# Graph convolution and expert layer: TensorE's gather code as loops of four steps

**Profile.** The page is one execution under the profiler, slowest core; times in us unless marked ns, Lnnn a source line. Parts: engine busy times, 40 slices in busy tenths (PEclk is TensorE's granted clock), DMA queues, the critical chain, the costliest instruction groups (busy, mean ns, idle before and its releaser), DMA issues. The chain is left out here.

```text
span 3363.2 us, 41466 instructions
## 1 busy us (share of the span) xinstructions
PE 2179.5 (65%) x11862; PEld 1883.6 (56%) x11863; DVE 1473.8 (44%) x3911; ACT 542.7 (16%) x979; POOL 1604.5 (48%) x1607
## 2 busy tenths in 40 slices
PE   2000566776677657767767765577910798989996
PEld 1000444675467547646747755567900686878885
DVE  7549666415641551362262111156441343434543
ACT  0073300120011001101101100033223121212221
POOL 1761266666666666666676676611047112111113
PEclk7555677888788879878878866687555898989998
DMA  7113343465456436636745533348024122221211
GB/s 197 41 33 108 100 113 111 137 206 146 111 146 198 143 105 200 183 108 174 205 112 172 172 93 91 91 127 252 8 100 156 61 64 85 78 70 55 79 63 31
DMA packets 231200, 397.31 MB, mean 118 GB/s; under 512 B 34882, under 2 KB 135905, under 8 KB 230860
## 3 DMA queue, kind: packets, MB, share of 16 engines
q0 software_dynamic: 76448, 200.97, 20.3%
q1 hardware_dynamic: 136940, 161.54, 16.8%
q10 hardware_dynamic: 17600, 32.15, 2.5%
HBM read 301.55 MB, written 101.29 MB: 120 GB/s over the span
## 5 line engine op out<-in xcount | busy, mean ns | idle before, releaser
L600 POOL DMA_INDIRECT arena<-z_table,arena x1228 | 1217.1, 991 | 713.3 <-issue 337.3
L1508 PE MATMUL bank<-arena 128*128 128x128 f32 x4912 | 828.0, 326 | 251.4 <-issue 221.4
L1508 PEld LDWEIGHTS bank<-arena 128*128 128x128 f32 x4912 | 774.8, 238 | 327.3 <-issue 281.1
L1104 DVE TENSOR_TENSOR nodes<-nodes,bank 128x256 f32 x307 | 129.0, 420 | 1092.7 <-remote 789.1
L667 POOL DMA_INDIRECT out<-arena x128 | 125.6, 981 | 618.2 <-DVE arena L1396 576.5
L1535 PE MATMUL bank<-arena 128*128 128x128 f32 (+1 forms) x1960 | 294.4, 300 | 81.4 <-issue 55.9
L1660 PE MATMUL bank<-arena 128*128 128x256 f32 (+1 forms) x1472 | 329.7, 384 | 24.4 <-issue 17.3
L1518 PE MATMUL bank<-arena 128*128 128x490 bf16 x528 | 186.4, 456 | 230.9 <-DVE arena L1115 168.2
L1672 PE MATMUL bank<-arena 128*128 128x256 f32 (+1 forms) x1472 | 326.0, 379 | 0.0
L1535 PEld LDWEIGHTS bank<-arena 128*128 128x128 f32 x1960 | 269.7, 214 | 91.7 <-issue 74.1
L1660 PEld LDWEIGHTS bank<-arena 128*128 128x128 f32 x1472 | 282.3, 196 | 65.4 <-issue 26.9
(11 more groups left out here) (271 smaller groups left out, 1899.8 us busy)
## 6 DMA issues: line engine op xcount, KB each, us to landing
arena<-z_table SPq DMA_DIRECT2D x120, 512.0 KB
xs<-zeros ACTq DMA_DIRECT2D x122, 257.0 KB
arena<-xs SPq DMA_DIRECT2D x43, 514.0 KB
arena<-z_table,arena POOLq DMA_INDIRECT x1228
arena<-in_L_ffn_w SPq DMA_DIRECT2D x16, 1024.0 KB, 9.2
z_table<-nodes SPq DMA_DIRECT2D x14, 896.0 KB, 7.4
arena<-in_x SPq DMA_DIRECT2D x97, 128.0 KB, 2.1
nodes<-in_x SPq DMA_DIRECT2D x12, 896.0 KB, 10.1
```

The source lines that it names most:

```text
L600: nc.gpsimd.indirect_dma_start(gath[:, slot, t, :], None, z_table, bass.IndirectOffsetOnAxis(ap=src_idx[:, tile_at:tile_at + 1], axis=0)). ...
L1104: nc.vector.tensor_tensor(where, where, agg_bank[step % AB][:, 0:D].rearrange("p (k c) -> p k c", k=KD), ALU.add).then_inc(S["agg_added"], 1)
L1508: last = nc.tensor.matmul(agg_bank[j][:, k * P:(k + 1) * P], gath[:, slot, t, k * P:(k + 1) * P], sel[:, step % SR, t, :], start=(t == 0), ...
```

**Timings so far.**

| what | before |
|---|---|
| median of 3 runs | 3313.66 us (3310.75 to 3362.82) |
| profiled execution, its own time | 3364.99 us, span 3363.2 us |
| TensorE busy | 2179.5 us (65%) |
| VectorE busy | 1473.8 us (44%) |
| GpSimd busy | 1604.5 us (48%) |
| ScalarE busy | 542.7 us (16%) |
| instruction queue q8 | 111 packets, 1.82 MB |

**Reference program.**

```python
x = x + gnn(layernorm(x))          # x: 12500 x 256 f32, 200000 edges (src, dst), dst sorted
#   gnn: deg = segment_sum(w, col) + 2;  dinv = rsqrt(deg);  xw = mems2 @ W
#        out = segment_sum(dinv[row]*w*dinv[col] * xw[row], col) + 2*dinv*dinv*xw
#        (7 further edges go from the nearest rows of r to node y)
x = x + ffn(layernorm(x))          # top-1 gate over 8 experts, capacity 1.25, relu MLP 256-1024-256
```

**Patch.** TensorE's steps run in hardware loops with a body of four steps: per piece one loop for counting and one for weighing, and one for the plain groups at the end. Of the weighing's 24 steps a piece the last four are written out, and the 25th chunk goes into the last of them. Semaphore waits become a loop counter's multiple plus a constant. So that rings divide the body, the selection ring grows from 3 to 4, the ring of strips' one-hot keys shrinks from 3 to 2 and that of low parts grows from 3 to 4, and the strips use two PSUM banks in place of three. VectorE builds one strip ahead, not two. The piece sizes become 144, 64, 48, 40, 24 tiles (320 in all), so there are 312 groups, 248 strips (124 steps), 120 weighing steps and 68 plain groups, where there were 307, 264 (132), 125 and 50.

```diff
-    SR = 3
+    SR = 4
-    PIECES = [152, 62, 48, 42, 36]
+    PIECES = [144, 64, 48, 40, 24]
...
+    BODY = 4
+    strip_step, chunk_step, here_step = [], [], 0
     for p in range(NP):
...
+        strip_step.append(here_step)
+        here_step += (STRIP0[p + 1] - STRIP0[p]) // 2
+        chunk_step.append(here_step)
+        here_step += PCH - 1
...
-    strip_bank = [bank[2], bank[3], bank[4]]
+    strip_bank = [bank[2], bank[3]]
...
-        oh_key = carve([3, 2, PW], BF16)
-        oh_low = carve([3, 2, P], BF16)
+        oh_key = carve([2, 2, PW], BF16)
+        oh_low = carve([4, 2, P], BF16)
...
             build_strip(0)
-            build_strip(1)
             for step in range(NG):
                 add_group(step)
                 if step + SR < NG:
                     select(step + SR)
                 for n in strips_of(step):
-                    if n + 2 < len(STRIPS):
-                        build_strip(n + 2)
+                    if n + 1 < len(STRIPS):
+                        build_strip(n + 1)
                     add_strip(n)
...
-            def group(step):
-                j, slot = step % AB, step % GS
-                pe.wait_ge(S["sel_ok"], step + 1)
-                pe.wait_ge(gathered[slot], (step // GS + 1) * 64)
-                if step >= AB:
-                    pe.wait_ge(S["agg_added"], adds_through(step - AB))
+            def group(i, q, step0, earlier):
+                pe.wait_ge(S["sel_ok"], q * BODY + (step0 + i + 1))
+                pe.wait_ge(gathered[i], q * 64 + (step0 // GS * 64 + 64))
+                if earlier is not None:
+                    pe.wait_ge(S["agg_added"], q * BODY + (earlier + i))
...
-            def count_strip(n):
+            def count_strip(n, q, first):
                 u, h = STRIPS[n]
-                pe.wait_ge(S["strip_ok"], n + 1)
-                if n >= 3:
-                    pe.wait_ge(S["strip_added"], n - 2)
+                pe.wait_ge(S["strip_ok"], q * (2 * BODY) + (n + 1))
+                if not first:
+                    pe.wait_ge(S["strip_added"], q * (2 * BODY) + (n - 1))
...
-            for step in range(NG):
-                group(step)
-                for n in strips_of(step):
-                    count_strip(n)
-                for n in chunks_of(step):
-                    weigh_chunk(n)
+            for p in range(NP):
+                s0, c0, n0 = strip_step[p], chunk_step[p], STRIP0[p]
+                turns = (STRIP0[p + 1] - n0) // (2 * BODY)
+                before = s0 - BODY + p + 1
+                if p == 0:
+                    for i in range(BODY):
+                        group(i, 0, 0, None)
+                        for j in range(2):
+                            count_strip(2 * i + j, 0, 2 * i + j < 2)
+                with pe.Fori(1 if p == 0 else 0, turns) as q:
+                    for i in range(BODY):
+                        group(i, q, s0, before)
+                        for j in range(2):
+                            count_strip(n0 + 2 * i + j, q, False)
+                before = c0 - BODY + p + 1
+                if p:
+                    pe.wait_ge(S["agg_added"], s0 + p)
+                nc.tensor.matmul(whole, zeros[:, 0:P], zeros[:, 0:KD * (P + 1)], start=True, stop=False)
+                with pe.Fori(0, (PCH - 1) // BODY - 1) as q:
+                    for i in range(BODY):
+                        group(i, q, c0, before)
+                        weigh_chunk(p, p * PCH + i, q, HB)
+                late = PCH - 1 - BODY
+                for i in range(BODY):
+                    group(i, 0, c0 + late, before + late)
+                    weigh_chunk(p, p * PCH + late + i, 0, HB)
+                weigh_chunk(p, p * PCH + PCH - 1, 0, NW - (PCH - 1) * HB)
+                nc.tensor.matmul(whole, zeros[:, 0:P], zeros[:, 0:KD * (P + 1)], start=False, stop=True).then_inc(S["piece_ps"], 1)
+            s0 = here_step
+            before = s0 - BODY + NP + 1
+            with pe.Fori(0, (NG - s0) // BODY) as q:
+                for i in range(BODY):
+                    group(i, q, s0, before)
```

More of the change, by code:

```diff
@@ L59, in build @@
     PCH = -(-NW // HB)
-    strip_at, chunk_at, piece_at, here_step = [], [], [], 0
+    BODY = 4
+    strip_step, chunk_step, here_step = [], [], 0
     for p in range(NP):
[L64 to L71, removed]
+        strip_step.append(here_step)
+        here_step += (STRIP0[p + 1] - STRIP0[p]) // 2
+        chunk_step.append(here_step)
+        here_step += PCH - 1
+    piece_at = [chunk_step[p] + PCH - 2 for p in range(NP)]
+    strip_at = [strip_step[p] + i // 2 for p in range(NP) for i in range(STRIP0[p + 1] - STRIP0[p])]
+    chunk_at = [chunk_step[p] + min(i, PCH - 2) for p in range(NP) for i in range(PCH)]
+    assert here_step <= NG and DG % BODY == 0 and (PCH - 1) % BODY == 0
+    assert all((STRIP0[p + 1] - STRIP0[p]) % (2 * BODY) == 0 for p in range(NP))
     def strips_of(step):
@@ L1111, in build_strip @@
                     for t in range(2):
-                        nc.vector.tensor_scalar(oh_low[:, u % 3, t, :], iota_b[:, :], low_h[:, 2 * u + t:2 * u + t + 1], None,
+                        nc.vector.tensor_scalar(oh_low[:, u % 4, t, :], iota_b[:, :], low_h[:, 2 * u + t:2 * u + t + 1], None,
                                                 ALU.is_equal)
                 for t in range(2):
-                    last = nc.vector.tensor_scalar(oh_key[:, n % 3, t, :], iota_h[:, :], key_h[:, h, 2 * u + t:2 * u + t + 1], None,
+                    last = nc.vector.tensor_scalar(oh_key[:, n % 2, t, :], iota_h[:, :], key_h[:, h, 2 * u + t:2 * u + t + 1], None,
                                                    ALU.is_equal)
@@ L1125, in add_strip @@
                 dve.wait_ge(S["strip_ps"], n + 1)
-                nc.vector.tensor_tensor(where, where, strip_bank[n % 3][:, 0:PW], ALU.add).then_inc(S["strip_added"], 1)
+                nc.vector.tensor_tensor(where, where, strip_bank[n % 2][:, 0:PW], ALU.add).then_inc(S["strip_added"], 1)
             def clear_counts(p):
@@ L1506, in group @@
                 for k in range(KD):
                     for t in range(GT):
-                        last = nc.tensor.matmul(agg_bank[j][:, k * P:(k + 1) * P], gath[:, slot, t, k * P:(k + 1) * P],
-                                                sel[:, step % SR, t, :], start=(t == 0), stop=(t == GT - 1))
+                        last = nc.tensor.matmul(agg_bank[i][:, k * P:(k + 1) * P], gath[:, i, t, k * P:(k + 1) * P],
+                                                sel[:, i, t, :], start=(t == 0), stop=(t == GT - 1))
@@ L1510, in group @@
                 last.then_inc(S["agg_ps"], 1)
-            def count_strip(n):
+            def count_strip(n, q, first):
                 u, h = STRIPS[n]
-                pe.wait_ge(S["strip_ok"], n + 1)
-                if n >= 3:
-                    pe.wait_ge(S["strip_added"], n - 2)
+                pe.wait_ge(S["strip_ok"], q * (2 * BODY) + (n + 1))
+                if not first:
+                    pe.wait_ge(S["strip_added"], q * (2 * BODY) + (n - 1))
                 for t in range(2):
-                    last = nc.tensor.matmul(strip_bank[n % 3][:, 0:PW], oh_low[:, u % 3, t, :], oh_key[:, n % 3, t, :],
+                    last = nc.tensor.matmul(strip_bank[n % 2][:, 0:PW], oh_low[:, u % 4, t, :], oh_key[:, n % 2, t, :],
@@ L1519, in count_strip, with weigh_chunk @@
                                             start=(t == 0), stop=(t == 1))
                 last.then_inc(S["strip_ps"], 1)
-            def weigh_chunk(n):
-                p, c, j = n // PCH, n % PCH, n % 2
+            def weigh_chunk(p, n, q, m):
+                j = n % 2
                 width = P + 1 if p == 0 else P
[L1526 to L1533, removed]
+                pe.wait_ge(S["count_ok"], q * BODY + (n + 1))
+                pe.wait_ge(S[f"z_in{j}"], q * (BODY // 2 * 16) + (n // 2 * 16 + 16))
+                for i in range(m):
@@ L1537, in weigh_chunk @@
                 last.then_inc(S["chunk_ps"], 1)
-                if c == PCH - 1:
-                    nc.tensor.matmul(whole, zeros[:, 0:P], zeros[:, 0:KD * (P + 1)], start=False, stop=True).then_inc(S["piece_ps"], 1)
-            for step in range(NG):
-                group(step)
-                for n in strips_of(step):
-                    count_strip(n)
-                for n in chunks_of(step):
-                    weigh_chunk(n)
+            whole = piece_bank[:, 0:KD * (P + 1)]
+            for p in range(NP):
[31 more added lines that the diff above has]
+                    group(i, q, s0, before)
             n_bad = pe.value_load(bad_i[0:1, 0:1], min_val=0, max_val=GROUPS)
```

**Outcome.** The kernel now needs 1.2% more time.

The change made the kernel slower by 1 to 2%: over 26 executions each, the ratio to the kernel before is 1.0123, with a 95% interval of 1.0068 to 1.0178. The medians are 3411.61 us after and 3360.32 us before. Executions of either kernel fall into two bands some 50 us apart, so the 3313.66 us that stand ahead of the prediction, a median of three of which two fell into the lower band, are low; lower band against lower and upper against upper, the change costs some 54 us (1.6%), and of the two profiled executions the one before lies in the upper band and the one after in the lower.

What follows compares the result with a forecast made beforehand. GpSimd's row gathers were taken to pace the gather; 618, 347 and 713 us sum to 1,678, some 120 less than about 1,798. About 105 us was taken off, giving 3,208 us, range 3,125 to 3,290.

Steps and rivals of the forecast that it cites:

- weighing 618 us: Gather, weighing: 120 steps at about 5.15 us, GpSimd's pace, once the loops remove most of TensorE's stutters.
- plain groups 347 us: Gather, plain groups at the end: 68 at 5.1 us, GpSimd's pace, once the loops remove most of TensorE's stutters.
- counting 713 us: Gather, counting: 124 steps at 5.75 us, about the pace before, from a cycle put at 5 to 6.7 us.
- what "issue" meant: TensorE's idle time, 1.37 us inside a weighing step, read as instructions coming too late in straight-line code; loops remove most.
- The gate stage: Another TensorE loop, some 14 steps a turn: 0.86 us blocks with no idle time listed, cited in support of loops.
- GpSimd's pace as a floor: Gather: four row gathers cost GpSimd 5.06 us a group; without 242 us of waiting for TensorE, 307 groups need 1,553 us.
- The tie of the shorter rings: Counting: a step's second strip is built only after its group's add, tying TensorE to VectorE; cycle 5 to 6.7 us.
- the five groups: Gather: the additional groups from the new piece sizes, already included in the stage's sum of 1,678 us.

**Why the prediction was wrong.**

The forecast was about 105 us less, from three terms for the gather: weighing 618 us, plain groups 347 us, counting 713 us. The changed kernel's trace has 718, 376 and 742 us, so 100, 29 and 29 us more, 158 in all.

**The main cause.** The kernel became slower because the loops gave nothing back and the new piece sizes add steps: the kernel before with the sizes alone took 1.0133 of its time, the whole change 1.0123. The loops were to let GpSimd go at its own pace, and they didn't, since TensorE was not short of instructions. While GpSimd issues row gathers one after the other, TensorE's signals that a group is done are often held back, up to 15 us, mostly until GpSimd stops. With one gather a group in place of four, and all other work of the stage kept, the mean lag from last matmul to add fell from 5.8 to 0.2 us in the plain groups, and TensorE's stutter (its gaps of over 0.5 us between matmuls, where no wait stands in the code) went from 189 to 4 us. The stage fell from 1836 to 1145 us, most of it because GpSimd issues three gathers less. With a quarter of the bytes in as many gathers nothing moved (5.62 us a plain group, 5.61 in the changed kernel). So it is the number of gathers (or of their rows), not their volume and not TensorE's code.

**The step that failed: what "issue" meant.** The prediction read TensorE's idle time without a named cause, inside accumulations, as instructions that come too late in straight-line code. The rows bore out the idle time, not the cause. The changed kernel's trace refutes it in two lines: the instruction queue has 66 packets in place of 111, and the single matmuls 0.7 us and more apart are still there. What was late was TensorE's signal, by 5.8 us on average in the plain groups. The changed kernel with its loops written out again took 1.0155 of the time before (1.0107 to 1.0204) and with loops 1.0123 (1.0068 to 1.0178): the loops themselves neither gain nor cost what these runs could show. The Trainium skill, in "Runtime: NRT & Kernel Launch", section "Instruction fetch mechanics", says that code comes in blocks of 16 KiB while the block before runs, mostly hidden; the traces agree, with 16 KB a packet and no sign that a packet more or less matters. The same section says that kernels prefer full unrolling because a jump out of the loaded window stalls; for jumps back over four steps no run here shows a stall.

**The evidence that misled.** The gate stage was taken as proof that a loop on TensorE doesn't stutter. It differs from the gather in a second way: GpSimd issues no row gathers in it. That this decided is borne out by the run with one gather a group, where loops of the same body have no such gap left in the gather. A contrast of two stages shows a cause only if one thing differs.

**GpSimd's pace as a floor.** The sum let weighing go at 5.15 us and plain groups at 5.1 because GpSimd needs 5.06 us for four gathers. In the changed kernel they took 5.98 and 5.61 us. With half of TensorE's matmuls it was 5.75 and 5.50 us; with GpSimd made to fill a buffer for 0.55 us after each group, 6.03 and 5.63 us, and there its waiting for TensorE fell from 260 to 131 us. GpSimd's waits looked like a loss that a faster TensorE would give back. In these two runs they were rather time that the stage needs away from gathering: taken up by a fill, they shrank, and with less work on TensorE only part of them came back.

**Counting.** The tie of the shorter rings was right: the second strip now waits for VectorE's add, selection and build. It was put at 5.75 us a step and measured 5.99, while the lag of the add fell from 4.8 to 1.3 us. GpSimd stops more often here, 91 times in the counting steps where it was 47 (stops over 0.5 us), which fits the shorter lags.

**Why slower and not the same.** The paces of weighing and plain groups stayed as they were, so the number of steps counts. The kernel before with the new piece sizes alone took 1.0133 of its time (1.0070 to 1.0196), as much as the whole change within the noise. In the traces of before and after the stage grew by 42 us: 18 additional plain groups cost 98 us, 5 weighing steps less give back 26 and 8 counting steps less 31, at a pace 0.13 us slower. At the paces of the kernel before, the sizes come to about 26 of the 42 us, and the slower counting to the other 16; why the run with sizes alone measured 44 us (1.33% of 3337) isn't settled, though its interval holds 26. That the five groups were paid for was in the sum; what was to pay for them didn't come.

**What stays open.** Which path holds TensorE's signals isn't shown, nor whether the last matmul of a group is itself done late, since the profile's ends of matmuls are modelled. That the path fills slowly and empties when GpSimd stops fits most lags (28 of the 33 over 5 us in the plain groups ended in or right behind a stop), but 5 ended while gathers went on, and a longer pause, or gathers of fewer rows, wasn't tried. The stutter, one instruction about every 0.7 us toward the end of a hold, looks like a full queue behind the held signals; that is argued, not shown.

**What to carry to other kernels.**

Idle time that the profile calls "issue" says that no cause was seen; before pricing a change that removes one, look at whether another engine's stop and start coincide with it, and at the queue that the supposed cause would use. Where a consumer starts long after its producer's last instruction and a third engine has just stopped, suspect the signal and not the producer; speeding up the producer gained little here, about 50 us of 1836 with half of TensorE's matmuls. GpSimd's issue pace was no floor that the stage could reach: it ran at 5.6 to 6.0 us a group where four gathers issue in 5.06. Count the gathers of a change, since the five added groups were paid at the full pace of the stage.

**What the runs showed of the hardware.**

- Signals of TensorE came up to 15 us after the last matmul's recorded end while GpSimd issued gathers of 128 rows every 1.26 us, and often two or more came through together. In the plain groups of the changed kernel 28 of the 33 that took over 5 us came in or right behind a stop of GpSimd of 1.4 to 3.6 us. With one gather per group, and stops of 0.83 us between them, they took 0.2 us.
- A gather of 128 rows costs GpSimd 979 ns with 256 bytes a row and 987 ns with 1 KB; the volume doesn't show.
- With half of TensorE's matmuls in the gather the granted clock of the plain groups fell from 0.71 to 0.50, and with one gather a group, TensorE busy without a break, it was 1.00. The lags of 6.3 us stood beside the first and those of 0.2 us beside the second.
- A loop of four weighing steps, or of four plain groups, brought its code once: 66 packets of 16 KB in place of 115 with the same steps written out.
